# First attention of a fused network: alternating array halves, a new order of half units, other PSUM banks

### What is the reference?

```python
def _L0_xattn_ref(y_q, x_kv, mask, Lx, Ly, Lo, Tx, Ty, To0, To1):
    temp = jnp.sqrt(jnp.asarray(Dp, y_q.dtype))                       # Dp = 64
    q = jnp.einsum('bnq,kqd->bknd', y_q, Ly) + Lo
    scores = jnp.einsum('bknd,bmp,kpd->bkmn', q, x_kv, Lx)
    scores = scores + mask[None, None, :, :]
    a = jax.nn.softmax(scores / temp, axis=-2)
    xt = jnp.einsum('bmp,kpd->bkmd', x_kv, Tx) + To0
    out = jnp.einsum('bkmn,bkmd,kqd->bnq', a, xt, Ty) + To1
    return out

x = x + jnp.tanh(g_xattn[0]) * _L0_xattn_ref(_layernorm(x, axis=-1), ctx_1024, mask_SxS2_ff0, ...)
x = x + jnp.tanh(g_ffn[0]) * _L0_ffn_ref(_layernorm(x, axis=-1), ...)
```

### What does the change do?

Scores and value products alternate r = 0 and r = 1 inside the loops, where r was the outer loop. `s_full` is then counted once a unit and not once a half. The transposes of the norm go ahead of the first keys, and keys, queries and scores of the units are mixed. The key copies of units 1 to 3 go from VectorE to ScalarE. Turns are given by half, half units come in the order `turns`, and the turns, value products and outputs of the first units stand between the scores of the later ones. The PSUM banks are given out anew, and two fillers (`keep_warm`) before the third value product go. The maxima, totals and reciprocals have a tile for each unit, and not one for two.

```diff
+        turns = ((0, 1), (0, 0), (1, 0), (1, 1), (2, 0), (2, 1), (3, 1), (3, 0))
+        nth = lambda u, r: turns.index((u, r)) + 1
-        norm = Norm(c, sem, sb, c.X, 1e-5, bank=c.bank[6])
+        norm = Norm(c, sem, sb, c.X, 1e-5, bank=c.bank[0])
...
+        q_bank = lambda u: c.bank[(2, 4, 3, 3)[u]]
+        k_bank = lambda u: c.bank[(1, 3, 7, 2)[u]]
+        v_bank = lambda n: c.bank[(4, 6, 1, 7)[n]]
+        s_bank = lambda u, r: c.bank[((5, 6), (0, 1), (7, 5), (6, 0))[u][r]]
+        t_bank = lambda u, r: c.bank[((0, 6), (4, 3), (4, 1), (3, 2))[u][r]]
+        sums = lambda u: c.bank[(2, 5, 0, 6)[u]]
...
             def scores(u):
-                for r in range(2):
-                    rows = slice(64 * r, 64 * r + 64)
-                    for b in range(B):
-                        for k in range(2):
+                for b in range(B):
+                    for k in range(2):
+                        for r in range(2):
+                            rows = slice(64 * r, 64 * r + 64)
                             last = pe.matmul(s_bank(u, r)[:, toks(2 * b + k)], qT[rows, 2 * u + k, toks(b)], kT[rows, 2 * u + k, toks(b)],
                                              start=True, stop=True)
-                    last.then_inc(s_full, 1)
+                last.then_inc(s_full, 1)
...
             def sum_values(u):
-                for r in range(2):
-                    pe.wait_ge((t_taken, t_taken_act)[r], u + 1)
-                    for b in range(B):
-                        for k in range(2):
-                            last = pe.matmul(sums[64 * r:64 * r + 64, toks(2 * k + b)], V[:, b, 2 * u + k, 64 * r:64 * r + 64],
+                pe.wait_ge(t_taken, u + 1)
+                pe.wait_ge(t_taken_act, u + 1)
+                for b in range(B):
+                    for k in range(2):
+                        for r in range(2):
+                            last = pe.matmul(sums(u)[64 * r:64 * r + 64, toks(2 * k + b)], V[:, b, 2 * u + k, 64 * r:64 * r + 64],
                                              PrT[r][:, toks(2 * b + k)], start=True, stop=True)
                 last.then_inc(pv_full, 1)
```

More of the change, by code:

```diff
@@ L619, in attention0 @@
         OT = [sb(f"OT{k}", [128, 2, NTOK]) for k in range(2)]
-        mx, nmx, tot, rec = ([sb(f"{n}{k}", [128, BLOCKS]) for k in range(2)] for n in ("max", "minus_max", "total", "rec"))
+        mx, nmx, tot, rec = ([sb(f"{n}{k}", [128, BLOCKS]) for k in range(UNITS)] for n in ("max", "minus_max", "total", "rec"))
         set_up, scaled, gated, to1_done, x_ready = (sem(n) for n in ("set_up", "scaled", "gated", "to1_done", "x_ready"))
@@ L624, in attention0 @@
         t_full, t_taken, pv_full, o_taken, out_full, x_done = (sem(n) for n in ("t_full", "t_taken", "pv_full", "o_taken", "out_full", "x_done"))
-        t_taken_act = sem("t_taken_act")
+        t_taken_act, k0_taken = sem("t_taken_act"), sem("k0_taken")
+        turns = ((0, 1), (0, 0), (1, 0), (1, 1), (2, 0), (2, 1), (3, 1), (3, 0))
+        nth = lambda u, r: turns.index((u, r)) + 1
         c.prepared, c.centred = sem("prepared"), sem("centred")
-        norm = Norm(c, sem, sb, c.X, 1e-5, bank=c.bank[6])
+        norm = Norm(c, sem, sb, c.X, 1e-5, bank=c.bank[0])
         moments = Moments(c, sem, sb, c.X, 1e-5, c.xn)
[L629 to L634, removed]
+        q_bank = lambda u: c.bank[(2, 4, 3, 3)[u]]
[4 more added lines that the diff above has]
+        sums = lambda u: c.bank[(2, 5, 0, 6)[u]]
+        result = c.bank[7]
         @run.sync
@@ L679, in queries @@
             def queries(u):
-                reached(pe, q_taken, u - 1)
                 for k in range(2):
@@ L687, in scores, with turn @@
                 pe.wait_ge(q_taken, u + 1)
-                pe.wait_ge(k_taken, u + 1)
-                reached(pe, s_taken, 2 * (u - 1))
-                for r in range(2):
-                    rows = slice(64 * r, 64 * r + 64)
-                    for b in range(B):
-                        for k in range(2):
+                pe.wait_ge(k0_taken, 1)
+                reached(pe, k_taken, u)
+                for b in range(B):
+                    for k in range(2):
+                        for r in range(2):
+                            rows = slice(64 * r, 64 * r + 64)
                             last = pe.matmul(s_bank(u, r)[:, toks(2 * b + k)], qT[rows, 2 * u + k, toks(b)], kT[rows, 2 * u + k, toks(b)],
                                              start=True, stop=True)
-                    last.then_inc(s_full, 1)
-            def turn(u):
-                for r in range(2):
[L701 to L704, removed]
+                last.then_inc(s_full, 1)
+            def turn(u, r):
+                pe.wait_ge(normed, nth(u, r))
+                for n in range(4):
+                    last = pe.transpose(t_bank(u, r)[:, toks(n)], Pr[u % 3][:, 4 * r + n, :], c.ident)
+                last.then_inc(t_full, 1)
             def sum_values(u):
-                reached(pe, o_taken, u)
                 pe.wait_ge(v_taken, 4 if u >= UNITS // 2 else 2)
-                for r in range(2):
-                    pe.wait_ge((t_taken, t_taken_act)[r], u + 1)
-                    for b in range(B):
-                        for k in range(2):
-                            last = pe.matmul(sums[64 * r:64 * r + 64, toks(2 * k + b)], V[:, b, 2 * u + k, 64 * r:64 * r + 64],
+                pe.wait_ge(t_taken, u + 1)
[4 more added lines that the diff above has]
+                            last = pe.matmul(sums(u)[64 * r:64 * r + 64, toks(2 * k + b)], V[:, b, 2 * u + k, 64 * r:64 * r + 64],
                                              PrT[r][:, toks(2 * b + k)], start=True, stop=True)
@@ L727, in out @@
                         last.then_inc(out_full, 1)
-            pe.wait_ge(set_up, 1)
             pe.wait_ge(c.loaded["first"], 16)
+            norm.tensor(pe)
             pe.wait_ge(c.loaded["Lx"], 16)
[L733 to L736, removed]
+            keys(0)
             pe.wait_ge(c.loaded["Ly"], 16)
@@ L739, in _ @@
             queries(0)
+            keys(1)
             queries(1)
             scores(0)
-            pe.wait_ge(k_taken, 4)
+            keys(2)
             scores(1)
+            keys(3)
             queries(2)
@@ L747, in _ @@
             values(0)
-            values(1)
[L749 to L754, removed]
+            turn(0, 1)
+            scores(2)
+            turn(0, 0)
+            pe.wait_ge(q_taken, 3)
+            queries(3)
+            pe.wait_ge(t_taken_act, 1)
+            values(1)
+            pe.wait_ge(s_taken, nth(1, 1))
+            values(2)
+            pe.wait_ge(v_taken, 1)
+            turn(1, 0)
+            values(3)
+            pe.wait_ge(k_taken, 3)
+            sum_values(0)
+            pe.wait_ge(v_taken, 2)
             scores(3)
+            turn(1, 1)
+            pe.wait_ge(v_taken, 4)
             pe.wait_ge(c.loaded["Ty"], 16)
[L757 to L766, removed]
+            out(0)
+            pe.wait_ge(s_taken, nth(2, 1))
+            sum_values(1)
+            turn(2, 0)
+            turn(2, 1)
+            turn(3, 1)
+            sum_values(2)
+            turn(3, 0)
+            out(1)
+            sum_values(3)
+            out(2)
+            out(3)
             centre_projections(c, pe)
@@ L777, in values, with keys @@
                 s.copy(V[:, b, 4 * half:4 * half + 4, :].rearrange("p k d -> p (k d)"), v_bank(n)).then_inc(v_taken, 1)
+            def keys(u):
+                act.wait_ge(k_full, u + 1)
+                s.copy(kT[:, 2 * u:2 * u + 2, :].rearrange("p k t -> p (k t)"), k_bank(u)).then_inc(k_taken, 1)
             def exp(u, r):
-                act.wait_ge(max_done, 2 * u + r + 1)
+                act.wait_ge(max_done, nth(u, r))
                 for n in range(4 * r, 4 * r + 4):
-                    last = s.activation(Pr[u % 3][:, n, :], Pr[u % 3][:, n, :], ACT.Exp, bias=nmx[u % 2][:, n:n + 1],
-                                        accum_out=tot[u % 2][:, n:n + 1])
+                    last = s.activation(Pr[u % 3][:, n, :], Pr[u % 3][:, n, :], ACT.Exp, bias=nmx[u][:, n:n + 1],
+                                        accum_out=tot[u][:, n:n + 1])
                 last.then_inc(exp_done, 1)
             def turned(u):
-                act.wait_ge(t_full, 2 * u + 2)
-                s.copy(PrT[1][:, :], t_bank(1)).then_inc(t_taken_act, 1)
+                act.wait_ge(t_full, nth(u, 1))
+                reached(act, pv_full, u)
+                s.copy(PrT[1][:, :], t_bank(u, 1)).then_inc(t_taken_act, 1)
             def take(u):
@@ L792, in take @@
                 for k in range(2):
-                    last = s.activation(OT[u % 2][:, k, :], sums[:, k * NTOK:(k + 1) * NTOK], ACT.Identity,
+                    last = s.activation(OT[u % 2][:, k, :], sums(u)[:, k * NTOK:(k + 1) * NTOK], ACT.Identity,
                                         bias=c["To0"][:, 2 * u + k:2 * u + k + 1])
@@ L797, in _ @@
             norm.take(act)
```

(63 more changed lines are left out.)

### What did one profiled run look like?

The page is one execution under the profiler, slowest core; times in us unless marked ns, Lnnn a source line. Parts: engine busy times, 40 slices in busy tenths (PEclk is TensorE's granted clock), DMA queues, the critical chain, the costliest instruction groups (busy, mean ns, idle before and its releaser), DMA issues.

```text
span 226.8 us, 4438 instructions; the slowest of 8 cores (225.0 to 227.0 us)
## 1 busy us (share of the span) xinstructions
PE 208.5 (92%) x1704; PEld 154.7 (68%) x1723; DVE 128.6 (57%) x403; ACT 85.4 (38%) x230; POOL 54.8 (24%) x85
## 2 busy tenths in 40 slices
PE   0798999899999999999999999999999999999992
PEld 0686678769999956856978876675366665675441
DVE  1379875267965567264767425627666156726443
ACT  2008877246424422723334213261152623271111
POOL 2100606648699010001020001001150001001620
PEclk9999999999999999999999999999999999999999
DMA  6999999500000009991000000000000000000000
GB/s 133 298 279 323 331 326 338 159 0 0 4 1 3 0 12 312 315 288 50 0 1 3 1 3 0 0 3 3 0 0 0 3 0 3 0 3 0 1 0 23
DMA packets 3908, 18.27 MB, mean 81 GB/s; under 512 B 816, under 2 KB 1200, under 8 KB 3248
## 3 DMA queue, kind: packets, MB, share of 16 engines
q1 hardware_dynamic: 3744, 16.88, 24.2%
q0 software_dynamic: 144, 1.11, 1.4%
HBM read 17.86 MB, written 0.13 MB: 79 GB/s over the span
## 4 chain that ended last, share of the span: by engine, by line
PE 74%; DVE 15%; issue 4%; DMA 3%; POOL 2%; ACT 2%; POOLq 0%; SPq 0%; DVEq 0%; ACTq 0%
PE P L385 13%; PE P L1288 6%; PE P L1035 5%; PE P L1280 4%; PE P L1259 4%; PE P L1240 4%; PE P L715 3%; PE P L671 3%; PE P L1020 3%; DMA attn_pack_Lx<-in_Lx 3%; PE P L1022 3%; PE P L1021 3%; DVE attn_probs L843 2%; PE P L724 2%; PE P L1765 2%
## 5 line engine op out<-in xcount | busy, mean ns | idle before, releaser
L385 PE MATMUL P<-zeros 128*128 128x512 bf16 x206 | 54.5, 380 | 0.9 <-ACT attn_Qs L1414 0.2
L385 PEld LDWEIGHTS P<-zeros 128*128 128x128 bf16 x223 | 20.8, 100 | 15.3
L1481 DVE TENSOR_REDUCE attn_q_strips<-P 128x8 fp32r<-128x1024 f32 x16 | 19.6, 1225 | 6.1 <-PE P L1259 5.9
L1421 ACT ACTIVATE attn_PrT<-P 128x512 f32<-128x512 f32 x32 | 17.1, 597 | 10.4 <-PE P L1280 10.3
L486 POOL TENSOR_TENSOR rstd<-attn_ve,minus_half 128x1 f32<-128x1 f32 x8 | 4.6, 572 | 61.8 <-DVE attn_ve L478 61.8
L782 ACT ACTIVATE attn_probs<-attn_probs,attn_minus_max 128x128 f32<-128x128 f32 x32 | 12.4, 392 | 5.9 <-DVE attn_minus_max L847 5.9
L1076 ACT ACTIVATE experts_gelu<-P 128x256 f32<-128x256 f32 (+1 forms) x24 | 9.0, 383 | 14.8 <-PE P L1022 10.8
L1020 PE MATMUL P<-experts_x_high,experts_ew_high 128*128 128x256 f32 (+1 forms) x48 | 14.1, 293 | 0.0
L357 POOL TENSOR_TENSOR experts_ew_low<-ew,experts_ew_high 128x704 fp32r<-128x704 f32 x8 | 13.7, 1707 | 0.6
L486 POOL TENSOR_TENSOR rstd<-attn_in_ve,minus_half 128x1 f32<-128x1 f32 x8 | 4.4, 552 | 38.8 <-DVE attn_in_ve L478 38.6
L1288 PE MATMUL P<-attn_PrT,V 128*9 128x128 f32 x256 | 13.6, 273 | 0.0
(11 more groups left out here) (295 smaller groups left out, 432.1 us busy)
## 6 DMA issues: line engine op xcount, KB each, us to landing
ew<-in_ew SPq DMA_DIRECT2D x8, 544.0 KB, 24.2
ew<-in_ew SPq DMA_DIRECT2D x1, 4096.0 KB, 17.4
pack_router<-in_router SPq DMA_DIRECT2D x1, 1360.0 KB, 27.9
router_pack_expert_bias<-in_expert_bias SPq DMA_DIRECT2D x1, 1280.0 KB, 20.0
pack_ones<-in_ones POOLq DMA_DIRECT2D x1, 1088.0 KB, 13.3
pack_attention<-in_attention SPq DMA_DIRECT2D x1, 1024.0 KB, 19.7
pack_rows<-in_rows SPq DMA_DIRECT2D x1, 861.0 KB, 11.9
pack_last<-in_last SPq DMA_DIRECT2D x1, 576.0 KB, 28.9
```

Source lines behind the costliest of these rows:

```text
L385: pe.matmul(bank, c.warm[:, 0:128], c.warm[:, :], start=True, stop=True)
L1421: s.activation(PrT[b][j][:, :, :].rearrange("p g q -> p (g q)"), pair[j // 2][:, j % 2, :], ACT.Exp).then_inc(exp_done, 1)
L1481: v.tensor_reduce(T[b][:, :, 2 * n:2 * n + 2, 3, 0].rearrange("p g j -> p j g"), pair[n].rearrange("p j (g k) -> p j g k", g=4), AX.X, ALU ...
```

### How long did it take before?

| what | value |
|---|---|
| time, median of 3 runs | 229.49 us (229.49 to 230.36) |
| the profiled execution's own time | 229.04 us |
| span of its slowest core | 226.8 us by the page, 227.0 us by the list of cores (cores 225.0 to 227.0) |
| TensorE matmul busy | 208.5 us (92%) |
| VectorE busy | 128.6 us (57%) |
| ScalarE busy | 85.4 us (38%) |
| GpSimd busy | 54.8 us (24%) |
| first attention | from the start to about 45 us |

### What was expected?

VectorE until about 26 us, then TensorE, bounds the first attention. Gains of 2.5, 2.8 and 1.5 us, about 0.5 back, end it 6 us earlier; GpSimd returns 0.3: 229.5 - 5.7 = 223.8 us, 8 in 10 between 222.0 and 226.5.

### What happened to the run time?

The edit saved 2.5% of the run time.

The changed kernel takes 224.1 us (median of four runs) against 229.49 us before: a ratio of 0.975 with a 95% interval of 0.9705 to 0.9795, or 5.4 us. One of the four runs, in which two cores were granted a lower clock, took 241.47 us and is left out of the ratio; the others lie between 223.31 and 224.16 us.

The account below looks back on a forecast made before the run.

Parts of the forecast that it names:

- the end of the stage: First attention: its last output, which ended at 45.07 us, would end near 39 us, 6 us earlier.
- The first scores begin near 13 us: Front of first attention: scores need only the first unit's keys and queries, so masks begin some 2.5 us earlier.
- Neighbours on different halves overlap: TensorE's score and value products: two halves would take 0.9 to 1.1 us for scores, 0.8 us for value products.
- The alternation takes 4 x 0.7 = 2.8 us off the tail: End of first attention: shorter value products of four units, down from 1.51 us each, would save 2.8 us.
- VectorE sets the front, and taking three key copies of 0.69 us off it is part of the gain: First attention until about 26 us: about 2.1 us of copies leave VectorE, counted inside the 2.5 us front gain.
- Early turns and outputs fill TensorE's gaps, for some 1.5 us, and ScalarE and VectorE end the tail, for 0.5 us back: First attention: filling gaps among the scores gains perhaps 1.5 us; ScalarE and VectorE's order ending the tail returns about 0.5 us.
- GpSimd's splits start about 4 us earlier, its slack of 2.44 us goes, and some 0.3 us with it: Before the next norm's root: splits start only about 4 us earlier, using up the 2.44 us slack and costing some 0.3 us.
- The layers behind move up whole: After the first attention: layers bound by TensorE shift earlier by the full gain, 229.5 - 5.7 = 223.8 us.
- The way to the other side: the halves don't overlap, and TensorE stands idle and loses its clock: First attention: the stage ends a microsecond or more later, about 231 us; slower was given 0.04.

### Why was the prediction right?

The time (223.8 us forecast, 224.1 us measured) and the end of the stage (near 39 us forecast; the last output ended at 39.3 us) came out. The main cause of the gain is the new order, which starts the scores early and puts the work of the first units between the scores of the later ones: with halves one after the other, and with the banks and copies that came with it, it made the kernel 1.35% faster (ratio 0.9865), 3.1 us of the 5.7 us that the ratio of the whole change gives. The alternation adds 2.6 us inside that order. In the old order, with TensorE's waits filled so that its clock held in this stage, it was worth 0.8 us (ratio 0.9967). The two parts work together, for the new order makes TensorE the chain up to 27.88 us, and the alternation shortens TensorE's work. Several steps of the forecast missed all the same, and that the sum came so near is partly luck.

Point by point:

- *The first scores begin near 13 us.* They began at 13.65 us, 1.9 us earlier than before and not 2.5 us. TensorE's first twelve records of keys and queries took 0.43 us each, up to 12.8 us; in the kernel before only the first eight were slow, at 0.47 us, up to 11.0 us.
- *Neighbours on different halves overlap.* They do. A score set went from 1.71 to 1.09 us, inside the estimate of 0.9 to 1.1 us; a value set from 1.51 to 1.02 us, where 0.8 us had been put.
- *The alternation takes 4 x 0.7 = 2.8 us off the tail.* This is the step that failed, in size and in place. A value set saves 0.49 us; with the value products put back to halves, the kernel took only 0.9 us more by the ratios (225.06 us), for in the changed kernel TensorE waits 0.71 us ahead of the second set, and GpSimd is busy some 0.35 us beyond the time at which the outputs let the next root begin. The larger part, 1.7 us, is in the scores at the front, for which the forecast had put nothing by itself. That it comes to 2.6 us in all is near the forecast by luck.
- *VectorE sets the front, and taking three key copies of 0.69 us off it is part of the gain.* This failed too. In the changed kernel TensorE is the chain without a break from 7.03 to 27.88 us, and with the three copies put back on VectorE the kernel took 224.28 us, no different by its ratio (0.9748 against 0.975). In the kernel before, VectorE waited 2.60, 1.01 and 1.11 us for TensorE ahead of its first three key copies, so these three stood in idle time and only the fourth on the chain:

```profile
11.02 0.69 DVE L828 COPY attn_kT<-P 128x512 f32<-128x512 f32 x1 [1.01 <-PE P L671]
...
12.83 0.69 DVE L828 COPY attn_kT<-P 128x512 f32<-128x512 f32 x1 [1.11 <-PE P L671]
```

- *Early turns and outputs fill TensorE's gaps, for some 1.5 us, and ScalarE and VectorE end the tail, for 0.5 us back.* No run measures either term by itself. VectorE is the chain up to 32.9 us, but then it goes through GpSimd's three splits, which run to 40.88 us; TensorE's last output ends beside them, at 39.31 us.
- *GpSimd's splits start about 4 us earlier, its slack of 2.44 us goes, and some 0.3 us with it.* The size came out: the first root's input was ready at 40.51 us and GpSimd was busy until about 0.35 us later. The working did not. Splits 4 us earlier in a stage that ends 6 us earlier would have left 0.44 us of the slack; they began only 3.0 us earlier (32.97 against 35.94 us), so the 0.3 us is luck.
- *The layers behind move up whole.* The first expert product moved by 5.70 us and the span by 5.6 us.
- *The way to the other side: the halves don't overlap, and TensorE stands idle and loses its clock.* The halves do overlap, and the clock held in three of the four runs of the changed kernel (0.996 to 0.999 on all cores). But a loss of clock can come with waits: with the alternation put alone into the old order the kernel took 246.13 us, with a clock of 0.81 for most of the span, and with fillers in TensorE's waits 229.2 us. There the loss cost some 17 us, where the forecast had put about 231 us in all, 1.5 us more than before.

What stays open: how much of the order's 3.1 us is the early start of the scores and how much the turns and outputs between them (no run parts them, nor the new banks, the norm's earlier transposes and the two fillers left out), and what brought the clock down in the old order: in four of five runs two or four of the cores kept it with the same program.

### What carries over to other kernels?

Two products that use only half of the array each are worth putting side by side where TensorE is what the others wait for (2.6 us here); in the old order, in which ScalarE ended the waits, they saved about 1 us. When a change makes TensorE faster without giving it other work, look at the granted clock before judging it: fillers in the waits showed here that 17 us were the clock's and not the products'. And when a chain that bounded a stage is shortened, ask which engine runs beside it with little room; here GpSimd's 2.44 us of room were used up at once.

### What did the runs show of the hardware?

With the alternation alone put into the old order, the mean clock of all eight cores was 0.87 in the profiled execution; on cores 0, 3, 4, 6 and 7 it went to 0.81 at 24 to 28 us of the core's span, in a stretch in which TensorE (on core 6) had waited 1.44 and 0.55 us ahead of alternating score sets, and it came back to 1.00 at 184 to 188 us. TensorE's busy share hardly changed over the return (10 us of 10, 9.98 and 10), but its products did: from 170 to 180 us 9.56 us of the 10 went to products of zeros, more than in any other such stretch since the fall, and behind the return the clock stayed at 1.00 although the products were mostly real again. What of this brought it back is not shown. The alternation is not needed for a fall: the kernel before had the four cores of one die at 0.825 to 0.872 in 2 of 18 runs. The page "TensorE: Matmul & The Clock Gate" of the Trainium skill tells in Part 1 of a peak-current limiter that takes a die to 13/16 of its clock, 1.95 GHz, when three of its cores run dense matmuls, and holds it while the load lasts. The level agrees (0.81). Whether it holds while the load lasts can't be read from this trace, since the load changed ahead of the return. That a die is taken as a whole doesn't agree: in three of the five runs two cores of a die kept 0.995 to 1.000 while its other two were at 0.87. And the changed kernel, with TensorE 92% busy in the profiled core, kept its clock on all eight cores in three runs of four.

At the start the records of keys and queries took 0.43 to 0.47 us each in the kernels before and after, and later 0.22 to 0.28 us for the same shape, while the granted clock reads 1.00 in all of these windows. In the chain of the kernel before:

```profile
7.24 3.75 PE P L671 x8
...
11.41 2.26 PE P L671 x8
```

The column doesn't show this slow beginning, the durations do.
